# Four transformer blocks on eight cores: 32-head scores as three products of split queries and keys, with smaller moves of loads, splits and order

### What is the reference?

```python
def _layer_norm(x, scale, offset):
    mu = jnp.mean(x, axis=-1, keepdims=True)
    var = jnp.var(x, axis=-1, keepdims=True)
    return (x - mu) * jax.lax.rsqrt(var + LN_EPS) * scale + offset

def _cross_attention(q_in, kv_in, wq, bq, wk, bk, wv, bv, wo, bo, bias_k, bias_v):
    qh = (q_in @ wq + bq).reshape(b, q_len, H, K)          # H = 16, K = 128
    kh = (kv_in @ wk + bk).reshape(b, t, H, K)
    vh = (kv_in @ wv + bv).reshape(b, t, H, K)
    kh = jnp.concatenate([kh, jnp.broadcast_to(bias_k, (b, 1, H, K))], axis=1)
    vh = jnp.concatenate([vh, jnp.broadcast_to(bias_v, (b, 1, H, K))], axis=1)
    logits = jnp.einsum('bqhk,bthk->bhqt', qh, kh) / scale # scale = sqrt(K)
    weights = jax.nn.softmax(logits, axis=-1)
    ctx = jnp.einsum('bhqt,bthk->bqhk', weights, vh).reshape(b, q_len, H * K)
    return ctx @ wo + bo
```

### What was edited?

- The scores of the 32 heads are made of three fp32r products (high query x high key, low x high, high x low) of 258 columns, where one f32 product of 257 columns was. ScalarE copies each head's high key (`keys_hi`), VectorE subtracts to get the low key (`keys_lo`) and makes a high and a low query in two operations where it made one. The scale moves from the queries to the keys.
- In a head, output(h-1) comes ahead of context(h), and parts of the third block's edges (context keys, context values) are put into the last heads.
- The first mask and `w1` are loaded ahead of two weight slices. The value row of the last block is copied behind the normalization.
- The first two weight splits go from GpSimd to VectorE; the order of some products, copies and loads of the first block changes.
- The epsilon comes in through three added elements of the statistics, and its own GpSimd operation is gone.

```diff
 def dve_norm(v, tag, ...):
...
-v.bn_stats(stat[:, c, :], rows(c) if rows else x[:, c, :])
+v.bn_stats(stat[:, c, 0:6], rows(c) if rows else x[:, c, :])
...
 def pool_rstd(g, tag):
-    g.tensor_scalar(rstd[:, c:c + 1], mv[:, c, 1:2], 1e-5, 0.0, ALU.add, ALU.add).then_inc(S("ln_eps"), 1)
-    g.wait_ge(S("ln_eps"), k + c + 1)
-    g.tensor_tensor(rstd[:, c:c + 1], rstd[:, c:c + 1], minus_half[:, :], ALU.pow)
+    g.tensor_tensor(rstd[:, c:c + 1], mv[:, c, 1:2], minus_half[:, :], ALU.pow)
...
 def pool_layer0(g):
+    g.memset(stat[:, :, 6:8], 0.0)
+    g.memset(stat[:, :, 8:9], 1e-5 * E)
...
 def sp_loads(sp):
+        if j == 10:
+            sp.wait_ge(*turns.filled("kk"))
+            load(sp, mask, 'm_self', "mask_in")
+            load(sp, w1, 'w1', "mlp1_in")
         sp_slice(sp, j)
-    sp.wait_ge(*turns.filled("kk"))
-    load(sp, mask, 'm_self', "mask_in")
-    load(sp, w1, 'w1', "mlp1_in")
...
 def dve_layer0(v):
     dve_rows(v)
+    for i in range(2):
+        low_part(v, i)
...
 def pe_heads(pe, a):
     def scores(h):
+        pe.wait_ge(S("l2_k_lo"), n + 1)
         for q in range(TC):
-            m = pe.matmul(ps[:, 2 * (h % 2) + q, 0:KEYS], qT[(h // 2) % 2][:, h % 2, q * P:(q + 1) * P], kT[a][:, h, :],
-                          start=True, stop=True)
+            for t, (w, k_) in enumerate(((qT_hi, kh_hi), (qT_lo, kh_hi), (qT_hi, kh_lo))):
+                m = pe.matmul(ps[:, 2 * (h % 2) + q, 0:KEYS2], w[(h // 2) % 2][:, h % 2, q * P:(q + 1) * P], k_[h % 2],
+                              start=(t == 0), stop=(t == 2))
...
     for h in range(H2):
         transposes(h)
         if h + 2 < H2:
             scores(h + 2)
         if h % 2 == 1 and 3 <= h and h // 2 + 2 < H2 // 2:
             queries(h // 2 + 2)
-        if a == 1 and h >= H2 - TC:
-            pe_context_values(pe, [h - H2 + TC])
-        context(h)
+        if h == H2 - 2:
+            tail_part(0)
+        if h == H2 - 1:
+            tail_part(1)
         if h:
             output(h - 1)
+        context(h)
+    tail_part(2)
     output(H2 - 1)
...
+def act_keys_hi(s, a, h):
+    n = H2 * a + h
+    if n >= 2:
+        s.wait_ge(S("l2_s_full"), n - 1)
+    s.activation(kh_hi[h % 2][:, 0:KEYS], kT[a][:, h, :], ACT.Copy).then_inc(S("l2_k_hi"), 1)
...
 def dve_heads(v, a):
     def queries(p):
         for e in range(2):
-            m = v.tensor_scalar(qT[p % 2][:, e, :], ps[:, 4, e * T:(e + 1) * T], col(f'c_bq{a + 1}', 2 * p + e), D2 ** -0.5,
-                                ALU.add, ALU.mult)
+            v.tensor_scalar(qT_hi[p % 2][:, e, :], ps[:, 4, e * T:(e + 1) * T], bias, None, ALU.add).then_inc(S("l2_q_hi"), 1)
+            v.wait_ge(S("l2_q_hi"), 2 * (8 * a + p) + e + 1)
+            m = v.scalar_tensor_tensor(out=qT_lo[p % 2][:, e, :], in0=ps[:, 4, e * T:(e + 1) * T], scalar=bias,
+                                       in1=qT_hi[p % 2][:, e, :].bitcast(F32), op0=ALU.add, op1=ALU.subtract)
...
+    def keys_lo(h):
+        n = H2 * a + h
+        v.wait_ge(S("l2_k_hi"), n + 1)
+        if n >= 2:
+            v.wait_ge(S("l2_s_full"), n - 1)
+        v.tensor_tensor(kh_lo[h % 2][:, 0:KEYS], kT[a][:, h, :], kh_hi[h % 2][:, 0:KEYS].bitcast(F32), ALU.subtract)\
+         .then_inc(S("l2_k_lo"), 1)
...
+    keys_lo(0)
     queries(0)
+    keys_lo(1)
     largest(0)
+    keys_lo(2)
...
     for h in range(H2):
...
         head_out(h)
+        if h + 3 < H2:
+            keys_lo(h + 3)
+        if a == 0 and h == H2 - 4:
+            dve_key_row(v)
...
 def pe_layer2(pe):
     for a in range(2):
         if a:
-            pe_context_keys(pe)
+            pe_context_keys(pe, [(g, k) for g in range(NG) for k in range(EC + 1)][4:])
...
 def dve_layer2(v):
-    dve_values3(v, 0, ps[:, VALUE_BANK, :])
     dve_norm(v, "i", rows=summed_heads(v, 1), x_written=heads_written(v, 1))
     dve_norm_out(v, "i", 'c_ln_mlp_scale', 'c_ln_mlp_offset')
+    dve_values3(v, 0, ps[:, VALUE_BANK, :])
```

More of the change, by code:

```diff
@@ L153, in bank_plan @@
     p += turn("v", *[f"vb{n}" for n in range(4)]) + turn("s", "r1") + turn("v", *[f"vb{n}" for n in range(4, S0)])
-    p += turn("s", "K1") + turn("v", "bonus", "g") + turn("s", "K2") + turn("v", "y0") + turn("s", "V0") + turn("v", "y1", "var")
-    p += turn("s", "V1", "K3") + turn("v", "rs") + turn("s", "K4") + tokens("wo") + turn("s", "V2", "K5") + norm("f")
+    p += turn("s", "K1") + turn("v", "g", "bonus") + turn("s", "K2") + turn("v", "y0") + turn("s", "V0", "V1") + turn("v", "y1", "var")
+    p += turn("s", "K3") + turn("v", "rs") + turn("s", "K4") + tokens("wo") + turn("s", "V2", "K5") + norm("f")
     p += turn("s", "V3") + turn("v", "kk") + turn("s", "rr") + tokens("fv") + turn("s", "K6", "V4", "K7")
@@ L159, in bank_plan @@
     p += norm("g", (6, 1)) + norm("h", (4, 5)) + norm("i", (2, 3))
-    p += [(f"m2h{m}", "s", pin) for m, pin in enumerate((4, 5, 2, 3))] + [(f"m2o{e}", "s", e) for e in range(EC)]
+    p += [(f"m2h{m}", "s", pin) for m, pin in enumerate((5, 2, 3, 4))] + [(f"m2o{e}", "s", e) for e in range(EC)]
     p += [("k3a", "s", 6), ("q3a", "v", 7), ("q3b", "v", 4), ("k3b", "v", 5), ("k3c", "v", 7), ("v3", "v", 3), ("own", "v", 2)]
@@ L185, in build @@
         cols = sb("cols", [P, NCOL])
-        bc = sb("bc", [P, NROW, E])
-        stat = sb("stat", [P, TC, 6])
+        with nc.sbuf_tensor("bc", [P, NROW, E], F32) as bc:
+            pass
+        k_split = sb("k_split", [P, 5, E], F32R)
+        sb("bc_high", [P, NROW - 5, E])
+        stat = sb("stat", [P, TC, 9])
         mv = sb("mv", [P, TC, 2])
@@ L193, in build @@
         z_a = sb("z_a", [P, 14560])
-        z_w = sb("z_w", [P, 7168])
+        with nc.sbuf_tensor("z_w", [P, 7168], F32) as z_w:
+            pass
+        sb("z_w_low", [P, 5120])
+        q_split = sb("q_split", [P, 4, 2, T], F32R)
         z_s = sb("z_s", [P, 5120])
@@ L275, in build @@
         prT = [cut(z_a, 13316 + 512 * n, 2, T) for n in range(2)]
-        qT = [cut(z_w, 5120 + 512 * n, 2, T) for n in range(2)]
-        small = {m: [cut(z_w, 6656 + 4 * n + 2 * i, TC) for i in range(2)] for n, m in enumerate(("neg", "sum", "inv"))}
+        KEYS2 = KEYS + 1
+        k_zone = k_split.rearrange("p a b -> p (a b)")[:, 0:4 * KEYS2].rearrange("p (n k) -> p n k", n=4)
+        small_zone = sb("small_zone", [P, 12])
+        qT_hi = [q_split[:, n] for n in range(2)]
+        qT_lo = [q_split[:, 2 + n] for n in range(2)]
+        kh_hi = [k_zone[:, n] for n in range(2)]
+        kh_lo = [k_zone[:, 2 + n] for n in range(2)]
+        small = {m: [cut(small_zone, 4 * n + 2 * i, TC) for i in range(2)] for n, m in enumerate(("neg", "sum", "inv"))}
         kw_pad = cut(z_s, 4096, EC, NH * HP)
@@ L338, in dve_norm @@
                     rows_done(c)
-                v.bn_stats(stat[:, c, :], rows(c) if rows else x[:, c, :]).then_inc(S("ln_stat"), 1)
+                v.bn_stats(stat[:, c, 0:6], rows(c) if rows else x[:, c, :]).then_inc(S("ln_stat"), 1)
                 v.wait_ge(S("ln_stat"), k + c + 1)
+                v.wait_ge(S("eps_set"), 2)
                 v.bn_aggr(mv[:, c, :], stat[:, c, :]).then_inc(S("ln_aggr"), 1)
@@ L352, in pool_rstd @@
                 g.wait_ge(S("ln_aggr"), k + c + 1)
-                g.tensor_scalar(rstd[:, c:c + 1], mv[:, c, 1:2], 1e-5, 0.0, ALU.add, ALU.add).then_inc(S("ln_eps"), 1)
-                g.wait_ge(S("ln_eps"), k + c + 1)
-                g.tensor_tensor(rstd[:, c:c + 1], rstd[:, c:c + 1], minus_half[:, :], ALU.pow).then_inc(S("ln_rstd"), 1)
+                g.tensor_tensor(rstd[:, c:c + 1], mv[:, c, 1:2], minus_half[:, :], ALU.pow).then_inc(S("ln_rstd"), 1)
         def pe_norm(pe, tag):
@@ L443, in pool_bias, with pe_inner @@
             g.tensor_tensor(x[:, :, :], x[:, :, :], rows2(name), ALU.add).then_inc(S("x_biased"), 1)
-        def pe_inner(pe, tag, wa):
-            for m in range(FC // 2):
+        def pe_inner(pe, tag, wa, pairs=range(FC // 2)):
+            for m in pairs:
                 pe_channels(pe, turns.open(pe, f"{tag}h{m}"), lambda k, e: wa[:, k, (2 * m + e) * P:(2 * m + e + 1) * P],
@@ L513, in sp_loads @@
             sp_slice(sp, 0, (1,))
+            sp_slice(sp, 1, (1,))
             load(sp, spread_v, 'spread_v', "spread_in")
-            sp_slice(sp, 1)
+            sp_slice(sp, 1, (0,))
             sp.dma_start(z_w[:, 2048:2048 + (S0 + 2) * P], d['centre']).then_inc(S("centre_in"), 16)
@@ L593, in act_split, with low_part @@
             s.activation(w_hi[:, part_region(i)], part_source(i)[0], ACT.Copy).then_inc(S("kv_hi"), 1)
+        def low_part(eng, i):
+            src, c = part_source(i)[0], part_region(i)
+            eng.wait_ge(S("kv_hi"), i + 1)
+            eng.tensor_tensor(w_lo[:, c], src, w_hi[:, c].bitcast(F32), ALU.subtract).then_inc(S("kv_lo"), 1)
         def pool_split(g, i):
-            src, c = part_source(i)[0], part_region(i)
             if i >= LATE:
                 split_ready(g, i)
-                g.tensor_copy(w_hi[:, c], src).then_inc(S("kv_hi"), 1)
```

(113 more changed lines are left out.)

### What did one profiled run look like?

One profiled execution on the slowest core, in us unless ns is written; L12 is line 12 of the kernel. 1 busy time (PEld: TensorE's weight loads), 2 busy tenths in 40 slices (PEclk: granted clock), 3 DMA queues, 4 the chain that ended last, 5 costly groups with the idle time before them and its releaser, 6 DMA issues.

```text
span 405.8 us, 6884 instructions; the slowest of 8 cores (401.4 to 405.8 us)
## 1 busy us (share of the span) xinstructions
PE 380.5 (94%) x2482; PEld 316.8 (78%) x2482; DVE 207.3 (51%) x534; ACT 196.1 (48%) x483; POOL 149.4 (37%) x188
## 2 busy tenths in 40 slices
PE   8998989969899998999999999979999998999997
PEld 6686878957678776788978989867789987887776
DVE  4669765356742678220244665542455654207940
ACT  2231525227772487725245656524465553427833
POOL 2340124605224442444235657544367664200010
PEclk9999999989899999999999999999999999999999
DMA  7998531451012030003999000008000000000000
GB/s 179 281 343 219 185 96 40 118 155 53 31 49 65 15 131 2 2 2 103 279 333 365 8 2 1 2 16 322 0 0 2 2 0 2 0 2 0 2 2 13
DMA packets 9525, 34.73 MB, mean 86 GB/s; under 512 B 1074, under 2 KB 2452, under 8 KB 7444
## 3 DMA queue, kind: packets, MB, share of 16 engines
q1 hardware_dynamic: 9492, 34.30, 27.1%
HBM read 34.16 MB, written 0.13 MB: 84 GB/s over the span
## 4 chain that ended last, share of the span: by engine, by line
PE 65%; issue 10%; DVE 9%; DMA 7%; POOL 6%; ACT 1%; SPq 0%; POOLq 0%; DVEq 0%
PE ps L1488 7%; PE ps L1468 6%; PE ps L1497 6%; DMA z_a<-wo_dram 5%; PE ps L393 4%; PE ps L1450 4%; PE ps L639 3%; PE ps L1479 3%; DVE z_a L937 3%; POOL w_lo L601 3%; PE ps L370 3%; PE ps L616 2%; PE ps L1871 2%; PE ps L1710 2%; PE ps L1148 2%
## 5 line engine op out<-in xcount | busy, mean ns | idle before, releaser
L1670 POOL TENSOR_TENSOR z_a<-z_a,z_w 128x512 f32<-128x512 f32 x32 | 33.1, 1038 | 47.6 <-DVE z_w L1606 46.5
L601 POOL TENSOR_TENSOR w_lo<-z_s,w_hi 128x512 fp32r<-128x512 f32 x24 | 31.0, 1296 | 33.1 <-DVE z_a L943 21.2
L1540 ACT ACTIVATE z_a<-ps,z_w 128x257 f32<-128x257 f32 x64 | 29.8, 472 | 18.1 <-DVE z_w L1598 18.1
L1488 PE MATMUL ps<-z_a,kv_zone 128*128 128x256 f32 x128 | 34.6, 392 | 1.8 <-DVE w_lo L1618 1.6
L1549 ACT ACTIVATE z_a<-ps 128x512 f32<-128x512 f32 x32 | 19.1, 597 | 34.6 <-PE ps L1479 34.6
L1468 PE MATMUL ps<-kv_zone,z_w 128*128 128x257 f32 x128 | 33.2, 382 | 0.2
L1616 DVE TENSOR_SCALAR w_hi<-ps,cols 128x256 fp32r<-128x256 f32 x32 | 15.5, 484 | 35.1 <-PE ps L1497 34.6
L1488 PEld LDWEIGHTS ps<-z_a,kv_zone 128*128 128x128 f32 x128 | 21.8, 189 | 10.4 <-ACT z_a L1549 8.7
L1598 DVE TENSOR_REDUCE z_w<-ps 128x2 f32<-128x514 f32 x32 | 22.2, 694 | 12.0 <-PE ps L1468 12.0
L1209 ACT ACTIVATE z_a<-z_a 128x256 f32<-128x256 f32 x64 | 28.3, 504 | 0.0
L1282 DVE SCALAR_TENSOR_TENSOR ps<-ps,z_a 128x512 f32<-128x512 f32 x32 | 21.5, 694 | 10.8 <-PE ps L1099 10.8
(11 more groups left out here) (269 smaller groups left out, 960.6 us busy)
## 6 DMA issues: line engine op xcount, KB each, us to landing
z_s<-wkv_dram SPq DMA_DIRECT2D x32, 256.0 KB, 3.6
z_a<-w_dram SPq DMA_DIRECT2D x2, 1024.0 KB, 12.5
z_w<-w_dram SPq DMA_DIRECT2D x2, 1024.0 KB, 6.2
z_s<-wq_dram SPq DMA_DIRECT2D x1, 2048.0 KB, 10.3
z_a<-wo_dram SPq DMA_DIRECT2D x1, 2048.0 KB, 19.2
z_a<-wq_dram SPq DMA_DIRECT2D x1, 2048.0 KB, 15.7
z_w<-wo_dram SPq DMA_DIRECT2D x1, 2048.0 KB, 20.8
z_a<-fc_dram SPq DMA_DIRECT2D x2, 1024.0 KB, 23.7
```

The source lines that it names most:

```text
L601: g.tensor_tensor(w_lo[:, c], src, w_hi[:, c].bitcast(F32), ALU.subtract).then_inc(S("kv_lo"), 1)
L1488: m = pe.matmul(ps[:, 6, 0:T], vh[a][:, kc, h * D2:(h + 1) * D2], prT[h % 2][:, kc, :], start=(kc == 0), stop=(kc == 1))
L1540: m = s.activation(pr[h % 2][:, q, :], ps[:, 2 * (h % 2) + q, 0:KEYS], ACT.Exp, bias=small["neg"][h % 2][:, q:q + 1], accum_out=small["sum ...
L1670: g.tensor_tensor(part, part, wide(small["inv"][h % 2], 2, [P, TC, T]), ALU.mult).then_inc(S("l2_norm"), 1)
```

### How long did it take before?

| what | value |
|---|---|
| median of 3 runs | 409.13 us |
| profiled execution: its time, its span on the slowest core | 407.79 us, 405.8 us |
| TensorE busy in the span | 380.5 us (94%) |
| VectorE, ScalarE, GpSimd busy | 207.3, 196.1, 149.4 us |
| ten heads of the first attention (222 to 259 us): TensorE, VectorE, ScalarE, GpSimd busy | 37.00, 21.71, 21.36, 23.52 us of 37 |
| TensorE waits before the first 16-channel attention, for the query copy behind the mask | 3.2 us, once |
| the load of the first mask in the chain of waits | 4.88 us |
| epsilon added in one normalization (GpSimd), then the power | 0.23 us, then 0.56 us |
| context-key products between the two attentions | 270.75 to 276.3 us |
| granted TensorE clock, mean of the slowest core | 0.991 |

### What happened to the run time?

The kernel now needs 6.2% more time.

The changed kernel takes 435.66 us (median of 4 runs, 433.82 to 437.0); the kernel before took 409.1 us on the same chip. The ratio is 1.0625 (95% interval 1.055 to 1.07): slower by about 26.5 us.

The account below looks back on a forecast made before the run. The prediction took TensorE to bound the 32-head attention, with the new code closing a loop through VectorE's low keys. From 409 us, +33 for the loops, -9 elsewhere and -2 of slack gave 431 us, range 418 to 442.

Parts of the forecast that it names:

- The main cause: 32-head loop: VectorE makes key h+3's low part behind head h's context operations; TensorE needs it one transpose block later.
- The loop's size: 32-head attention loops: +1.0 us per head without queries, +1.7 with; 16.5 us per layer, +33 us for both.
- The steps elsewhere: Outside the 32-head loops: mask wait, epsilon step, context keys and value row together save about 9 us.
- the -3 us that was forecast: Mask load: its wait of 3.2 us goes, -3 us.
- the moved splits: First weight splits, moved from GpSimd to VectorE: taken as neutral.
- the 2.5 us for keys and value row that were forecast: Four of twelve context-key steps leave the second normalization's path; the value row moves behind the last: -2.5 us.
- the normalizations there: Epsilon step leaves eight normalizations, 0.3 us or more each: -3 us.
- The arithmetic gain: 32-head scores: split products issue in 0.73 us against 0.87; with hidden waits, 4 to 8 us gained over 32 heads.
- The other side: 32-head loop: low keys early enough, TensorE never waits; heads -6, rest -9, time 394 us; chance of faster 0.10.
- 2 us of slack: Slack that the chains may have at the ends: taken as a further 2 us off the time.
- a ring: 32-head loop: context product, context operations, low key and back to TensorE take 2.7 us; scores and output add 0.73 each.

### Why was the prediction right?

It said 431 us (418 to 442) and slower; 435.7 us were measured. The main cause is the one it named. VectorE made the low key of head h+3 behind the two operations on the context of head h, and TensorE needed it one transpose later: in the profile after, the scores wait 26 times for that subtraction, 30.6 us in all. With that one subtraction moved ahead of the context operations the kernel took 405.5 us instead of 435.7. With the product order put back (context ahead of output) and the low key left, it took 438.2.

That the total came within 5 us is in part luck: 4 us of gain that the prediction missed elsewhere stand against 6 us of cost that it missed at the starts of the attentions.

- **The loop's size.** The forecast was 4.1 and about 6.0 us for a head without and with a query product (3.09 and 4.30 before); 4.04 and 5.74 us were measured. From the query product of heads 4 and 5 to the last output, summed over both attentions, that is +33 us forecast and +31 us measured. It was worked out from the context product (1.02 us), two operations of 0.48 us, the subtraction (0.4 estimated, 0.42 measured) and two hand-overs between the engines (0.1 and 0.2 taken, 0.05 and 0.14 measured); its terms add up to 4.2 rather than 4.1 us.
- **The steps elsewhere.** The forecast of -9 us was too small: with full-precision scores and all else changed the kernel took 395.5 us, 13 us less than before. 7.0 us of it lie ahead of the first 16-channel attention. There the kernel before waited for a weight slice's split on GpSimd (79.1 us) and then for the mask's load (80.8 to 85.7 us), and TensorE stood 3.2 us; after, the chain runs from product to product. That wait is the -3 us that was forecast. The other 3.8 us were gained before it: the last product that both kernels have ahead of it started at 74.45 us before and at 70.62 us with full-precision scores. The prediction took the moved splits there as neutral and named no gain for the reordered products; which of them gave it was not tried apart.
- **The order of output and context.** The prediction gave it no price. With early low keys, output ahead of context took 405.5 us and context ahead of output 408.8, so the new order is worth 3.3 us; with full-precision scores the two loops are 3.1 us shorter than in the kernel before. Between the two attentions (context keys, one normalization) 1.8 us were gained, behind them (value row, the last normalization) 0.3 us. Neither was tried apart, but together they are less than the 2.5 us for keys and value row that were forecast, with nothing over for the normalizations there.
- **The start of the attentions.** The prediction took no cost there. The split puts low keys and doubled query operations in front of the first scores, and up to the query product of heads 4 and 5 the two starts are 6 us longer in the changed kernel than with full-precision scores. One cause: the low key of head 2 waits for a high key that ScalarE copies only behind the first exponentials (in the kernel with early low keys VectorE stood 4.4 us for it over both attentions, 2.8 us on undisturbed cores), and the next query copies wait behind it. Moving that subtraction two places took 3.2 us off the kernel with early low keys (406.0 to 402.8), 1.5 of it on every undisturbed core.
- **The arithmetic gain.** The step "by arithmetic alone the three products give 4 to 8 us" was wrong. TensorE does need less for them, 0.72 us of issue against 0.87. But in the full kernel with early low keys they cost 10 us more than the full-precision product (405.5 against 395.5). On cores with an undisturbed clock the difference is 9.3 us: 5.9 in the starts up to the query product of heads 4 and 5, 2.1 more from there to the first transposes (4.9 us against 3.8 in each attention), and only 1.0 in the heads themselves. The heads gain nothing because the queries take four VectorE operations of 0.48 us (two before), for which the next scores and, by way of the context operations behind them, the next output wait: a head without a query product takes 3.17 us where full precision takes 2.94, and one with a query product 4.18 against 4.31. In heads with no query product near, both take 2.94 us: the scores are 0.15 us shorter, and the output behind them takes 0.92 us instead of 0.77, as it waits for the context's low part.
- **The other side.** The prediction gave 394 us should the low keys come early enough; with them early 405.5 us were measured, 11 above, since the heads gained nothing and the starts cost what they did.
- **The sum.** Counted from the kernel with full-precision scores, the misses are: 4 us too little gain elsewhere (-13 for -9), no start cost (+6), a loop 1 us too small (+34 for +33), and 2 us of slack that did not come. That leads from 431 to 436.

The Trainium skill, page "FP8 and Floating Point Precision", section "TensorE Precision Notes", says that true fp32 makes four passes through the array. An estimate by that rule: three products would save a quarter of the passes. The chain of waits shows 0.87 us against 0.72 us, a sixth.

### What carries over to other kernels?

When an operation is added to an engine's in-order list, ask which operations stand ahead of it and what they wait for: 0.42 us of work put behind a consumer of TensorE cost 1.1 to 1.3 us per head on TensorE, because it closed a ring, and made it wait for nothing when put ahead. A product made cheaper by splitting its operands is paid on the engines that split; TensorE gained 0.15 us of issue per head, two more VectorE operations of 0.48 us per pair of heads took that back (1 us lost over both attentions), and the longer starts cost 8 us on top. So look at the start of a loop as well as at its steady heads. Price a bundle part by part: here 13 us of real gain lay beneath a 40 us loss.

### What did the runs show of the hardware?

VectorE's subtraction of two SBUF tensors (the low key, 128x257) takes 0.42 us where GpSimd is idle, as in the kernel after. In the kernel with early low keys it overlaps GpSimd's products and takes 0.70 to 0.89 us. Its timeline:

```profile
226.91 1.03 POOL L1741 TENSOR_TENSOR z_a<-z_a,small_zone 128x512 f32<-128x512 f32 x1
227.34 0.89 DVE L1682 TENSOR_TENSOR k_split<-kv_zone,k_split 128x257 fp32r<-128x257 f32 x1
...
231.14 1.04 POOL L1741 TENSOR_TENSOR z_a<-z_a,small_zone 128x512 f32<-128x512 f32 x1 [2.31 <-DVE small_zone L1662]
...
231.75 0.70 DVE L1682 TENSOR_TENSOR k_split<-kv_zone,k_split 128x257 fp32r<-128x257 f32 x1
...
232.13 1.46 POOL L1725 TENSOR_TENSOR w_lo<-z_s,w_hi 128x512 fp32r<-128x512 f32 x1
```

Both times VectorE's operation ends 0.27 to 0.29 us behind the end of GpSimd's (227.94 and 232.18 us), though it began 0.60 us ahead of that end once and 0.43 us the other time; all 24 low keys of this core that began well under such a product do the same. The GpSimd operation that began under VectorE's takes 1.46 us instead of 1.28. The Trainium skill, page "SBUF — State Buffer", section "SBUF: two separate sides", says that a VectorE operation with two SBUF inputs and a GpSimd operation that reads SBUF exclude each other, the later one being blocked until the first is done. These rows agree, with 0.28 us of VectorE's 0.42 left over behind the end of GpSimd's. VectorE's operations that read the PSUM (queries and context) kept their 0.47 to 0.49 us beside GpSimd's.
